# A gated block on one core: expert rows gathered by 48 gathers of 128 rows in place of 64 of 96

## The chip, the cores and the metric

The kernel runs on one core of a Trainium2 chip. The metric is device microseconds (us) of one execution, as the median of several runs; the profile comes from one more execution of the same program. TensorE is called PE, VectorE DVE, ScalarE ACT, GpSimd POOL, and SyncE SP. "L451" is line 451 of the kernel before.

## The reference

The block adds a cross attention and a mixture of 64 experts to the input, each behind a gate. Here it is cut to the part that the change touches.

```python
def _L0_ffn_ref(hidden_states, gate_weight, Wg, Wu, Wd, Sg, Su, Sd):
    K, NG, TG, C = (TOP_K, N_GROUP, TOPK_GROUP, CAPACITY)      # 6, 8, 3, 96
    x = hidden_states.reshape(-1, H)                            # 1024 x 256
    scores = jax.nn.softmax(x @ gate_weight.T, axis=-1)         # 1024 x 64
    ...
    topk_w, topk_i = jax.lax.top_k(tmp_scores, K)
    flat = topk_i.reshape(-1)
    oh = jax.nn.one_hot(flat, E, dtype=jnp.int32)
    pos = jnp.sum(jnp.cumsum(oh, axis=0) * oh, axis=-1) - 1
    slot = flat * C + jnp.minimum(pos, C - 1)
    tok = jnp.arange(T * K) // K
    buf = jnp.zeros((E * C, H), x.dtype).at[slot].set(x[tok]).reshape(E, C, H)
    g = jnp.einsum('ech,emh->ecm', buf, Wg)                     # M = 176
    u = jnp.einsum('ech,emh->ecm', buf, Wu)
    out = jnp.einsum('ecm,ehm->ech', jax.nn.silu(g) * u, Wd).reshape(E * C, H)
    yk = out[slot].reshape(T, K, H)
    y = jnp.sum(yk * topk_w[..., None], axis=1)
    shared = jax.nn.silu(x @ Sg.T) * (x @ Su.T) @ Sd.T
    return (y + shared).reshape(B, S, H)

x = x + tanh(g_xattn[0]) * xattn(layernorm(x), ctx_2048, ...)
x = x + tanh(g_ffn[0]) * _L0_ffn_ref(layernorm(x), ...)
```

Each expert has 96 slots of rows; a token goes to six experts.

## The kernel before

The program is written by hand for each engine; semaphores tie the engines together, and each engine runs its own list in order. Up to about 99 us it does the attention. From there to about 128 us it chooses experts: DVE finds the best six per token, sorts the tokens of every expert (L959 to L970), and PE puts the sorted lists together (L1329, L1332) into `slots`, a tile of 96 slots by 64 experts. Beside this PE computes the shared expert, whose last step is `shared_early` (L1309).

Then comes the loop over the 64 experts. For expert e the work goes round the engines as follows.

- POOL gathers the 96 rows of e from the `table` in HBM (`gather`, L451) into one of eight buffers `gx`. The row numbers are the column e of `gidx`, which DVE makes from `slots` (L981, semaphore `idx_done`). Gather e+8 waits until PE has transposed the rows of e (`gT_psum`).
- PE transposes them in two pieces (`rows_across`, L1340), DVE copies them to one of two buffers `gxT` (L987), PE multiplies them with the gate and up weights (`up`, L1349).
- ACT applies silu (L626), DVE multiplies (L991), PE transposes the hidden rows (`hidden_across`, L1357 and L1358), DVE copies (L995), PE multiplies with the down weights for two experts at once (`down`, L1366 and L1369).
- ACT copies the result into one of eight buffers `orow` (`rows_out`, L633), and POOL scatters the 96 rows to HBM (`scatter`, L455).

POOL's list sets the order of its two kinds of indirect DMA: at its step e it issues gather e+8 and then scatter e-4 (L462 to L469). PE's list in its step e is `up(e)`, `hidden_across(e-2)`, `rows_across(e+2)`, and in even steps `down` of experts e-4 and e-3 (L1375 to L1382). SP loads the expert weights, sixteen experts ahead; each pair of loads waits for a `down` (L333). After the loop the six rows of each token are read back, weighted and added (from about 325 us).

Of the kernel before, what the change touches and what calls it, by code (L numbers as in the profile page):

```python
# [56 lines left out]
GBUF = 8  # L57
OBUF = 8
# [11 lines left out]
def gated_block(nc, a, out):  # L70
# [3 lines left out]
    with ctx:  # L74
# [32 lines left out]
        for _ in range(2):  # L107
# [26 lines left out]
        gx = [cut(D, CAP) for _ in range(GBUF)]  # L134
# [34 lines left out]
        parity = slotc[:, 2 + 2 * EXPERTS:]  # L169
        tokv = xn[:, 0:4].rearrange("p b h -> p (b h)").rearrange("p (i t) -> p i t", i=2)  # L170
# [22 lines left out]
        gxT = [cut(KC * CAP).rearrange("p (k t) -> p k t", k=KC) for _ in range(2)]  # L193
# [25 lines left out]
        gidx = sb("gidx", [CAP, EXPERTS], u32)  # L219
        sidx = sb("sidx", [CAP, EXPERTS], u32)  # L220
# [46 lines left out]
        gT_psum, gxT_done, up_psum, silu_done, hid_done, hidT_psum, hidT_done, down_psum, orow_done, sidx_done = [  # L267
            sem(n) for n in ("gT_psum", "gxT_done", "up_psum", "silu_done", "hid_done", "hidT_psum", "hidT_done", "down_psum",
# [94 lines left out]
        def _(pool):  # L363
# [95 lines left out]
            for e in range(GBUF):  # L459
                gather(e)  # L460
# [208 lines left out]
        def _(dve):  # L669
# [310 lines left out]
            link(v.tensor_tensor(slots, slots, empty[:], ALU.add))  # L980
            v.tensor_scalar(gidx[:], slots, -1.0 / RANK, T + 0.4, ALU.mult, ALU.add).then_inc(idx_done, 1)  # L981
# [3 lines left out]
            def rows_across(e):  # L985
                dve.wait_ge(gT_psum, e + 1)
                v.tensor_copy(gxT[e % 2], bank[e % 2][:, 0:KC * CAP].rearrange("p (k t) -> p k t", k=KC)).then_inc(gxT_done, 1)  # L987
# [30 lines left out]
            for e in range(2):  # L1018
                rows_across(e)
# [468 lines left out]
```

## Time and profile before

| what | value |
|---|---|
| median of 3 runs | 351.21 us (348.94 to 353.45) |
| the profiled execution's own time | 353.78 us |
| its span, first to last instruction | 351.9 us |
| mean granted clock of PE | 0.952 |
| PE, DVE, ACT, POOL busy | 294.3, 173.8, 111.6, 167.7 us |

The span is the time between the first and the last instruction; the execution's own time is 1.9 us longer than that. "Busy" counts the time in which an engine works on an instruction; POOL's indirect DMAs count as POOL's time while POOL writes their descriptors, not while the data moves. In the timeline a row gives start, duration, engine, line, operation and tiles, the number of instructions merged, and in brackets the idle time before it with what ended it. "remote" is a release that the trace can't put down to an instruction, and "issue" a wait for nothing that it shows. The windows view gives the busy time of each engine in a stretch.

### The profile page before, as it was taken

The page shows a single profiled execution, that of the slowest core. Times are in us where ns is not written, and L with a number is a line of the kernel's source. Part 1 is how long each engine was busy: PE and PEld are TensorE (multiplying, and loading weights), DVE is VectorE, ACT ScalarE, POOL GpSimd, SP SyncE. Part 2 cuts the span into 40 slices and gives each one's busy share as a digit, 9 for nine tenths or more (in the row PEclk, how much of TensorE's full clock was granted, in tenths as well). Part 3 has the DMA queues.
Part 4 walks back from the last instruction along what each step waited for, and adds up shares of the span by engine and source line. Part 5 has one row for each costly group of instructions (what it writes and reads, how often), then busy time and mean ns, then how long its engine had stood idle before and what let it go on. Part 6 is the DMA issues. An engine that isn't in the chain of part 4 may idle for free.

```text
span 351.9 us, 5682 instructions
## 1 busy us (share of the span) xinstructions
PE 294.3 (84%) x1981; PEld 180.2 (51%) x1982; DVE 173.8 (49%) x535; ACT 111.6 (32%) x276; POOL 167.7 (48%) x200
## 2 busy tenths in 40 slices
PE   0999779888898987399897797779788979989896
PEld 0455557666554674255454454335444545556675
DVE  2598346895888964314244334334331333233363
ACT  0692334667543251022122112211222323243101
POOL 7506001447406247346776575557556655644300
PEclk9999978999999999679999999999899889999969
DMA  7999910000692002156886697679668775213895
GB/s 219 373 352 383 407 60 2 3 5 2 242 352 87 0 21 81 46 169 207 300 277 218 201 317 228 217 246 307 200 219 295 213 268 199 78 47 79 296 380 180
DMA packets 29649, 68.40 MB, mean 194 GB/s; under 512 B 4630, under 2 KB 11958, under 8 KB 28982
## 3 DMA queue, kind: packets, MB, share of 16 engines
q1 hardware_dynamic: 21840, 54.41, 45.3%
q0 software_dynamic: 6144, 12.59, 11.1%
q10 hardware_dynamic: 1638, 1.05, 1.0%
q8 instruction: 16, 0.26, 0.3%
q14 instruction: 11, 0.09, 0.1%
HBM read 53.09 MB, written 14.94 MB: 193 GB/s over the span
## 4 chain that ended last, share of the span: by engine, by line
PE 63%; another core or an unknown queue 11%; DVE 11%; issue 7%; ACT 4%; DMA 2%; POOL 1%; SPq 0%; DVEq 0%; POOLq 0%
PE psum L1349 16%; PE psum L1366 6%; PE psum L1058 5%; PE psum L1369 4%; PE psum L1404 4%; PE psum L1340 3%; PE psum L1110 3%; PE psum L1123 3%; PE psum L1253 3%; DVE scratch L961 2%; PE psum L1139 2%; DVE order L960 2%; PE psum L1357 2%; PE psum L1064 2%
## 5 line engine op out<-in xcount | busy, mean ns | idle before, releaser
L1349 PE MATMUL psum<-stream,rows 128*96 128x352 f32 x256 | 91.1, 479 | 6.3 <-issue 4.6
L455 POOL DMA_INDIRECT parts<-ctxT,sidx x64 | 59.9, 935 | 61.4 <-ACT ctxT L633 47.8
L995 DVE COPY rows<-psum 128x192 f32<-128x192 f32 x64 | 22.8, 357 | 106.8 <-remote 50.5
L451 POOL DMA_INDIRECT scratch<-table,gidx x64 | 60.6, 947 | 23.4 <-issue 16.2
L1349 PEld LDWEIGHTS psum<-stream,rows 128*96 128x96 f32 x256 | 37.1, 165 | 36.6 <-issue 20.0
L633 ACT ACTIVATE ctxT<-psum 96x256 f32<-96x256 f32 x64 | 20.8, 375 | 82.6 <-remote 47.5
L1357 PE MATMUL psum<-ident,rows 96*128 96x96 f32 x64 | 16.9, 264 | 24.0 <-DVE rows L995 18.3
L1366 PE MATMUL psum<-stream,rows 128*96 128x256 f32 x128 | 36.4, 410 | 0.0
L1357 PEld LDWEIGHTS psum<-ident,rows 96*128 96x128 f32 x64 | 9.2, 144 | 41.0 <-issue 36.0
L987 DVE COPY rows<-psum 128x192 f32<-128x192 f32 x64 | 22.4, 350 | 15.7 <-PE psum L1340 11.6
L626 ACT ACTIVATE rows<-psum 96x176 f32<-96x176 f32 x43 | 13.3, 314 | 49.5 <-remote 27.4
L766 DVE TENSOR_REDUCE rowmax<-psum 128x8 f32<-128x1024 f32 x16 | 19.0, 1219 | 9.3 <-PE psum L1110 9.3
L1369 PE MATMUL psum<-stream,rows 48*96 48x256 f32 x128 | 22.9, 436 | 0.0
L1340 PE MATMUL psum<-ident,scratch 96*128 96x96 f32 x128 | 21.9, 254 | 0.6 <-DMA scratch<-table,gidx 0.6
L1366 PEld LDWEIGHTS psum<-stream,rows 128*96 128x96 f32 x128 | 20.1, 178 | 4.3
L1253 PE MATMUL psum<-ctxT,sgu 128*128 128x512 f32 (+1 forms) x48 | 21.6, 595 | 0.0
L561 ACT ACTIVATE stream<-psum 128x1024 f32<-128x1024 f32 x16 | 16.1, 1024 | 10.5 <-PE psum L1127 10.5
L410 POOL TENSOR_SCALAR xn<-xq,ors 128x256 f32<-128x256 f32 x7 | 3.4, 481 | 32.4 <-DVE ors L800 32.3
L1058 PE MATMUL psum<-ctxT,scratch 128*128 128x512 f32 x16 | 10.0, 793 | 8.3 <-DMA ctxT<-ctxT_in 8.3
L1358 PE MATMUL psum<-ident,rows 96*48 96x96 f32 x64 | 16.2, 254 | 0.0
L1340 PEld LDWEIGHTS psum<-ident,scratch 96*128 96x128 f32 x128 | 15.2, 146 | 1.4 <-DMA scratch<-table,gidx 0.7
L1369 PEld LDWEIGHTS psum<-stream,rows 48*96 48x96 f32 x128 | 8.4, 167 | 12.7 <-issue 12.7
(210 smaller groups left out, 458.6 us busy)
## 6 DMA issues: line engine op xcount, KB each, us to landing
stream<-wmain_in SPq DMA_DIRECT2D x64, 480.0 KB
parts<-zeros SPq DMA_DIRECT2D x1, 6144.0 KB, 28.2
stream<-parts SPq DMA_DIRECT2D x5, 1024.0 KB, 6.9
stream<-wrem_in SPq DMA_DIRECT2D x32, 112.0 KB
x<-x_in SPq DMA_DIRECT2D x2, 512.0 KB, 6.4
ctxT<-ctxT_in SPq DMA_DIRECT2D x2, 512.0 KB, 7.9
table<-rows SPq DMA_DIRECT2D x8, 128.0 KB, 8.7
scratch<-table,gidx POOLq DMA_INDIRECT x64
```

The source lines that it names most:

```text
L451: g.indirect_dma_start(gx[e % GBUF], None, table, bass.IndirectOffsetOnAxis(gidx[:, e:e + 1], 0)).then_inc(got_rows[e % GBUF], 16)
L455: g.indirect_dma_start(parts, bass.IndirectOffsetOnAxis(sidx[:, e:e + 1], 0), orow[e % OBUF], None).then_inc(out_done[e % OBUF], 16)
L633: s.activation(orow[e % OBUF], bank[4 + e % 2][0:CAP, 0:D], ACT.Copy).then_inc(orow_done, 1)
L987: v.tensor_copy(gxT[e % 2], bank[e % 2][:, 0:KC * CAP].rearrange("p (k t) -> p k t", k=KC)).then_inc(gxT_done, 1)
L995: v.tensor_copy(hidT[e % 4], bank[6][:, 0:2 * CAP]).then_inc(hidT_done, 1)
L1058: last = t.matmul(bank[UNIT_BANK[u]][:], w, src[:, k, 512 * h:512 * h + 512], start=(k == 0), stop=(k == KC - 1))
L1253: last = t.matmul(bank[2 * (u % 2) + i][0:n], sgu[:, k, i, m0:m0 + n], hT[:, k, 512 * h:512 * h + 512], start=(k == 0), stop=(k == KC - 1))
L1340: last = t.transpose(bank[e % 2][:, CAP * k:CAP * k + CAP], gx[e % GBUF][:, P * k:P * k + P], ident[0:CAP, 0:CAP])
L1349: last = t.matmul(bank[UP_BANK[e % (LAG + 1)]][0:CAP, 0:WG], gxT[e % 2][:, k], wgu[slot][:, k], start=(k == 0), stop=(k == KC - 1))
L1357: t.transpose(bank[6][:, 0:CAP], hid[e % (LAG + 1)][:, 0:P], ident[0:CAP, 0:CAP])
L1366: t.matmul(bank[4 + e % 2][0:CAP, 0:D], hidT[e % 4][:, 0:CAP], wdn[main_slot(e)], start=True, stop=False)
L1369: last = t.matmul(bank[4 + e % 2][0:CAP, 0:D], hidT[e % 4][rows_at, CAP:2 * CAP], wrem[slot][rows_at], start=False, stop=True)
```

## The change

Four experts have 4 x 96 = 384 slots, which is three times 128. The new kernel gathers these 384 rows by three gathers of 128 rows, so a gather holds rows of two experts: all 96 of one and 32 of the next, 64 and 64, or 32 and 96. The row numbers must then stand on 128 partitions in the new order. PE moves them: seven small products of `slots` with pieces of the identity (`SHIFTS`) write a 128 x 48 tile, and DVE turns it into `fetch`, the new table of row numbers, in one instruction. `gidx` is still made, but in the loop's first step. The transposed rows of four experts stand side by side in one buffer `gxT` of 384 columns; `up` takes its 96 columns from there. The first shared-down product is split so that the seven products can stand in it.

```diff
+FOUR = 4 * CAP
+PER4 = FOUR // P
+GATHERS = EXPERTS // 4 * PER4
+SHIFTS = ((0, 0, 0, 96, 0), (0, 1, 0, 32, 96), (1, 1, 32, 96, 0), (1, 2, 0, 64, 64), (2, 2, 64, 96, 0), (2, 3, 0, 32, 32), (2, 3, 32, 96, 64))
+def gathers_for(e):
+    return PER4 * (e // 4) + min(e % 4 + 1, PER4)
...
-        gx = [cut(D, CAP) for _ in range(GBUF)]
+        gx = [cut(D) for _ in range(GBUF)]
+        gxT = xn[:, 4:7].rearrange("p b h -> p (b h)").rearrange("p (k t) -> p k t", k=KC)
-        gxT = [cut(KC * CAP).rearrange("p (k t) -> p k t", k=KC) for _ in range(2)]
+        fetch = sb("fetch", [P, PER4, EXPERTS // 4], u32)
...
-            def gather(e):
-                g.indirect_dma_start(gx[e % GBUF], None, table, bass.IndirectOffsetOnAxis(gidx[:, e:e + 1], 0)).then_inc(got_rows[e % GBUF], 16)
+            def gather(n):
+                q, j = n // PER4, n % PER4
+                g.indirect_dma_start(gx[n % GBUF], None, table, bass.IndirectOffsetOnAxis(fetch[:, j, q:q + 1], 0)).then_inc(got_rows[n % GBUF], 16)
...
             for e in range(EXPERTS + BEHIND):
-                if e + GBUF < EXPERTS:
-                    pool.wait_ge(gT_psum, e + 1)
-                    gather(e + GBUF)
+                n = PER4 * (e // 4) + e % 4
+                if e % 4 < PER4 and n + GBUF < GATHERS:
+                    pool.wait_ge(gT_psum, n + 1)
+                    gather(n + GBUF)
...
-            link(v.tensor_tensor(slots, slots, empty[:], ALU.add))
-            v.tensor_scalar(gidx[:], slots, -1.0 / RANK, T + 0.4, ALU.mult, ALU.add).then_inc(idx_done, 1)
+            v.tensor_tensor(slots, slots, empty[:], ALU.add).then_inc(slots_done, 1)
+            dve.wait_ge(slot_psum, 2)
+            v.tensor_scalar(fetch[:].rearrange("p j q -> p (j q)"), bank[1][:, 256:256 + GATHERS], -1.0 / RANK, T + 0.4, ALU.mult, ALU.add).then_inc(idx_done, 1)
...
-                v.tensor_copy(gxT[e % 2], bank[e % 2][:, 0:KC * CAP].rearrange("p (k t) -> p k t", k=KC)).then_inc(gxT_done, 1)
+                v.tensor_copy(gxT[:, :, P * (n % PER4):P * (n % PER4) + P], bank[n % 2][:, 0:KC * P].rearrange("p (k t) -> p k t", k=KC)).then_inc(gxT_done, 1)
...
-            shared_early(2)
-            shared_early(3)
+            split = SD_PAIRS[2][0]
+            shared_part(split, (0, 1))
+            pe.wait_ge(slots_done, 1)
+            for j, i, s0, s1, p0 in SHIFTS:
+                last = t.matmul(bank[1][p0:p0 + s1 - s0, 256 + 16 * j:256 + 16 * j + 16], ident[0:CAP, s0:s1], slots[:, i:EXPERTS:4], start=True, stop=True)
+            last.then_inc(slot_psum, 1)
+            shared_part(split, (2,)).then_inc(sd_psum, 1)
+            for b in SD_PAIRS[2][1:] + SD_PAIRS[3]:
+                shared_part(b, range(3)).then_inc(sd_psum, 1)
...
-                    last = t.transpose(bank[e % 2][:, CAP * k:CAP * k + CAP], gx[e % GBUF][:, P * k:P * k + P], ident[0:CAP, 0:CAP])
+                    last = t.transpose(bank[n % 2][:, P * k:P * k + P], gx[n % GBUF][:, P * k:P * k + P], ident[:])
...
-                pe.wait_ge(gxT_done, e + 1)
+                pe.wait_ge(gxT_done, gathers_for(e))
-                    last = t.matmul(bank[UP_BANK[e % (LAG + 1)]][0:CAP, 0:WG], gxT[e % 2][:, k], wgu[slot][:, k], start=(k == 0), stop=(k == KC - 1))
+                    last = t.matmul(bank[UP_BANK[e % (LAG + 1)]][0:CAP, 0:WG], gxT[:, k, CAP * (e % 4):CAP * (e % 4) + CAP], wgu[slot][:, k], start=(k == 0), stop=(k == KC - 1))
...
                 if e + 2 < EXPERTS:
-                    rows_across(e + 2)
+                    for n in range(gathers_for(e + 1), gathers_for(e + 2)):
+                        rows_across(n)
```

On POOL, where the loop begins, the list before reads as follows (`parts<-ctxT,sidx` is a scatter, `scratch<-table,gidx` a gather).

```order
L451 DMA scratch<-table,gidx 96x256 [waits idx_done,table_out]
L451 DMA scratch<-table,gidx 96x256 x7
L451 DMA scratch<-table,gidx 96x256 [waits gT_psum,parts_zero]
L451 DMA scratch<-table,gidx 96x256 [waits gT_psum] x4
L455 DMA parts<-ctxT,sidx 12352x256 [waits orow_done,sidx_done]
L451 DMA scratch<-table,gidx 96x256 [waits gT_psum]
L455 DMA parts<-ctxT,sidx 12352x256 [waits orow_done]
```

The last two rows repeat to the end of the gathers: one gather, one scatter. On the same engine and place the list now reads (L463 is the gather, L467 the scatter):

```order
L463 DMA scratch<-table,fetch 128x256 [waits idx_done,table_out]
L463 DMA scratch<-table,fetch 128x256 x7
L463 DMA scratch<-table,fetch 128x256 [waits gT_psum,parts_zero]
L463 DMA scratch<-table,fetch 128x256 [waits gT_psum] x3
L467 DMA parts<-ctxT,sidx 12352x256 [waits orow_done,sidx_done]
L463 DMA scratch<-table,fetch 128x256 [waits gT_psum]
L467 DMA parts<-ctxT,sidx 12352x256 [waits orow_done]
L463 DMA scratch<-table,fetch 128x256 [waits gT_psum]
L467 DMA parts<-ctxT,sidx 12352x256 [waits orow_done] x2
```

Twelve gathers in place of thirteen stand ahead of the first scatter, and then three gathers in place of four stand between four scatters; every fourth pair of scatters has no gather between.

On PE, where the slots are put together, the list before reads:

```order
L1332 MATMUL psum<-ident,scratch 96x64 [waits last_done]
L1332 MATMUL psum<-ident,scratch 96x64
L1306 MATMUL psum<-sdn,scratch 128x256 [waits sact_done]
L1306 MATMUL psum<-sdn,scratch 128x256 x11
L1340 MATMUL psum<-ident,scratch 128x96 [waits got_rows0]
```

And now (L1347 is the old L1332, L1355 the shared-down product, L1362 the seven products that move slots, L1370 the transposes of gathered rows):

```order
L1347 MATMUL psum<-ident,scratch 96x64 [waits last_done]
L1347 MATMUL psum<-ident,scratch 96x64
L1355 MATMUL psum<-sdn,scratch 128x256 [waits sup_done,sact_done]
L1355 MATMUL psum<-sdn,scratch 128x256
L1362 MATMUL psum<-scratch,ident 96x16 [waits slots_done]
L1362 MATMUL psum<-scratch,ident 32x16
L1362 MATMUL psum<-scratch,ident 64x16 x2
L1362 MATMUL psum<-scratch,ident 32x16 x2
L1362 MATMUL psum<-scratch,ident 64x16
L1355 MATMUL psum<-sdn,scratch 128x256 x10
L1370 MATMUL psum<-ident,scratch 128x128 [waits got_rows0]
```

Two of the twelve shared products stand ahead of a new wait on DVE (`slots_done`), then the seven small ones, then the other ten.

## Rows read from the trace of the kernel before

**Rows 1.** The page, part 1: busy us, share of the span, instructions.

```profile
PE 294.3 (84%) x1981; PEld 180.2 (51%) x1982; DVE 173.8 (49%) x535; ACT 111.6 (32%) x276; POOL 167.7 (48%) x200
```

**Rows 2.** Windows: us, each engine's busy us (instructions), granted clock, DMA share, GB/s.

```profile
164.12:297.73 133.61, 111.93 (x530) 62.36 (x531) 48.81 (x150) 29.71 (x101) 83.15 (x88) 0.96 0.75 246
297.73:308.39 10.66, 10.15 (x51) 5.57 (x49) 3.56 (x12) 3.49 (x13) 6.52 (x7) 1.00 0.22 65
```

**Rows 3.** Timeline of ACT: the copies of two experts' results, four times.

```profile
164.12 0.65 ACT L633 ACTIVATE ctxT<-psum 96x256 f32<-96x256 f32 x2 [1.92 <-remote]
...
212.71 0.65 ACT L633 ACTIVATE ctxT<-psum 96x256 f32<-96x256 f32 x2 [5.40 <-remote]
...
224.82 0.65 ACT L633 ACTIVATE ctxT<-psum 96x256 f32<-96x256 f32 x2 [4.00 <-remote]
...
297.73 0.65 ACT L633 ACTIVATE ctxT<-psum 96x256 f32<-96x256 f32 x2 [3.52 <-remote]
```

**Rows 4.** Timeline of POOL, one period of the loop.

```profile
213.37 0.94 POOL L455 DMA_INDIRECT parts<-ctxT,sidx  x1 [2.53 <-ACT ctxT L633]
214.61 0.92 POOL L451 DMA_INDIRECT scratch<-table,gidx  x1 [0.31 <-issue]
...
222.02 0.92 POOL L451 DMA_INDIRECT scratch<-table,gidx  x1 [0.30 <-PE psum L1340]
225.48 0.94 POOL L455 DMA_INDIRECT parts<-ctxT,sidx  x1 [2.53 <-ACT ctxT L633]
```

**Rows 5.** Timeline of PE in that period.

```profile
215.24 1.42 PE L1349 MATMUL psum<-stream,rows 128*96 128x352 f32 x4
...
219.31 0.68 PE L1369 MATMUL psum<-stream,rows 48*96 48x256 f32 x4
219.91 1.42 PE L1349 MATMUL psum<-stream,rows 128*96 128x352 f32 x4
...
225.43 0.27 PE L1357 MATMUL psum<-ident,rows 96*128 96x96 f32 x1 [1.56 <-DVE rows L995]
```

**Rows 6.** Timeline of POOL, the period in which the gathers run out.

```profile
298.38 0.94 POOL L455 DMA_INDIRECT parts<-ctxT,sidx  x1 [2.06 <-ACT ctxT L633]
...
305.80 0.94 POOL L455 DMA_INDIRECT parts<-ctxT,sidx  x1 [0.30 <-issue]
309.05 0.94 POOL L455 DMA_INDIRECT parts<-ctxT,sidx  x1 [2.31 <-ACT ctxT L633]
```

**Rows 7.** Groups by line and form: busy us, mean ns of one, idle before.

```profile
L451 POOL DMA_INDIRECT scratch<-table,gidx x64 | 60.6, 947 | 23.4 <-issue 16.2 <-DVE gidx L981 4.1 <-PE psum L1340 2.7
...
L987 DVE COPY rows<-psum 128x192 f32<-128x192 f32 x64 | 22.4, 350 | 15.7 <-PE psum L1340 11.6 <-remote 3.8 <-DVE scratch L1005 0.2
L1340 PE MATMUL psum<-ident,scratch 96*128 96x96 f32 x128 | 21.9, 254 | 0.6 <-DMA scratch<-table,gidx 0.6
...
L966 DVE TENSOR_TENSOR x<-psum,x 128x256 f32<-128x256 f32 x8 | 2.9, 415 | 2.2 <-PE psum L1306 2.2
...
L1235 PE MATMUL psum<-ident,rows 128*128 128x128 f32 x16 | 2.5, 278 | 0.1
```

**Rows 8.** Timeline of PE where the slots are put together.

```profile
126.21 0.50 PE L1332 MATMUL psum<-ident,scratch 128*96 128x64 f32 x4
126.55 5.41 PE L1306 MATMUL psum<-sdn,scratch 128*128 128x256 f32 x24
```

**Rows 9.** The chain that ended last, 126 to 136 us: start, us, what.

```profile
127.26 0.23 DVE scratch L980
...
127.52 0.20 DVE gidx L981
...
128.58 1.18 POOL scratch L451
...
132.68 0.38 PE psum L1340 x2
133.06 0.10 issue
133.17 1.40 PE psum L1349 x4
134.56 0.17 PE psum L1340 x2
```

More of the change, by code:

```diff
@@ L266, in gated_block @@
             sem(n) for n in ("sg_psum", "sgate_done", "sact_done", "sd_psum", "base_done")]
-        gT_psum, gxT_done, up_psum, silu_done, hid_done, hidT_psum, hidT_done, down_psum, orow_done, sidx_done = [
-            sem(n) for n in ("gT_psum", "gxT_done", "up_psum", "silu_done", "hid_done", "hidT_psum", "hidT_done", "down_psum",
+        slots_done, gT_psum, gxT_done, up_psum, silu_done, hid_done, hidT_psum, hidT_done, down_psum, orow_done, sidx_done = [
+            sem(n) for n in ("slots_done", "gT_psum", "gxT_done", "up_psum", "silu_done", "hid_done", "hidT_psum", "hidT_done", "down_psum",
                              "orow_done", "sidx_done")]
@@ L458, in _ @@
             pool.wait_ge(idx_done, 1)
-            for e in range(GBUF):
-                gather(e)
+            for n in range(GBUF):
+                gather(n)
             pool.wait_ge(parts_zero, 16)
             for e in range(EXPERTS + BEHIND):
-                if e + GBUF < EXPERTS:
-                    pool.wait_ge(gT_psum, e + 1)
-                    gather(e + GBUF)
+                n = PER4 * (e // 4) + e % 4
+                if e % 4 < PER4 and n + GBUF < GATHERS:
+                    pool.wait_ge(gT_psum, n + 1)
+                    gather(n + GBUF)
                 if e == BEHIND:
@@ L1001, in row_step @@
                 if i == 0:
-                    link(v.scalar_tensor_tensor(out=empty[:], in0=slots, scalar=0.0, in1=spare[0:CAP], op0=ALU.is_equal, op1=ALU.mult))
-                    dve.wait_ge(idx_done, 1)
+                    v.scalar_tensor_tensor(out=empty[:], in0=slots, scalar=0.0, in1=spare[0:CAP], op0=ALU.is_equal, op1=ALU.mult)
+                    link(v.tensor_scalar(gidx[:], slots, -1.0 / RANK, T + 0.4, ALU.mult, ALU.add))
                     link(v.scalar_tensor_tensor(out=slots, in0=gidx[:], scalar=float(RANK), in1=slots, op0=ALU.mult, op1=ALU.add))
@@ L1017, in _ @@
             ROW_STEPS = 4
-            for e in range(2):
-                rows_across(e)
+            for n in range(gathers_for(1)):
+                rows_across(n)
             for e in range(EXPERTS):
@@ L1334, in _, with shared_part, rows_across @@
             pe.wait_ge(sact_done, 6)
-            shared_early(2)
-            shared_early(3)
-            def rows_across(e):
-                pe.wait_ge(got_rows[e % GBUF], 16 * (e // GBUF + 1))
+            pe.wait_ge(sup_done, 6)
+            def shared_part(b, chunks):
+                for c in chunks:
+                    m0, n = SCH[c]
+                    last = t.matmul(bank[SD_AT[b][0]][:, SD_AT[b][1]:SD_AT[b][1] + D], sact[0:n, c * T + P * b:c * T + P * b + P], sdn[0:n, c], start=(c == 0), stop=(c == 2))
+                return last
+            split = SD_PAIRS[2][0]
[7 more added lines that the diff above has]
+                shared_part(b, range(3)).then_inc(sd_psum, 1)
+            def rows_across(n):
+                pe.wait_ge(got_rows[n % GBUF], 16 * (n // GBUF + 1))
                 for k in range(KC):
-                    last = t.transpose(bank[e % 2][:, CAP * k:CAP * k + CAP], gx[e % GBUF][:, P * k:P * k + P], ident[0:CAP, 0:CAP])
+                    last = t.transpose(bank[n % 2][:, P * k:P * k + P], gx[n % GBUF][:, P * k:P * k + P], ident[:])
                 last.then_inc(gT_psum, 1)
@@ L1370, in down @@
                 last.then_inc(down_psum, 1)
-            for e in range(2):
-                rows_across(e)
+            for n in range(gathers_for(1)):
+                rows_across(n)
             pe.wait_ge(base_done, TILES)
@@ L1379, in _ @@
                 if e + 2 < EXPERTS:
-                    rows_across(e + 2)
+                    for n in range(gathers_for(e + 1), gathers_for(e + 2)):
+                        rows_across(n)
                 if e % 2 == 0 and e >= LAG + 2:
```

5 lines of the change are left out of this document (3 added, 2 removed).

## Prediction

> **What bounds the kernel now.** I read the page first, then the windows, then the timelines of ACT, POOL and PE in the loop. PE is busy for 84% of the span and POOL for 48% [rows 1]; by that alone a change that spares POOL gathers would be worth nothing. But the shares are means over stages, and the loop over the experts, more than half of the span, looks different. There the reader is to see a period. ACT's copies of results come in pairs of pairs, and every second one waits long for a "remote" release: from 164.12 (experts 4 and 5) to 297.73 us (experts 48 and 49) there are 44 experts in 133.61 us, or 11 periods of four experts with 12.15 us each [rows 3].
>
> In one such period POOL runs eight indirect DMAs end to end, four scatters and four gathers. From 214.61 to 222.02 us there are six steps, so one step takes 1.235 us, of which 0.92 to 0.94 are the instruction and 0.30 the way to the next. Then POOL stands still: the scatter at 225.48 waited 2.53 us for ACT [rows 4]. So 12.11 us (213.37 to 225.48) are 8 x 1.235 = 9.88 us of POOL's list and 2.23 us of pause.
>
> PE would be quicker. Where nothing holds it, two experts take 4.67 us (from the up products at 215.24 to those at 219.91), so four take 9.34 us, and 12.15 us is no pace that its work asks for [rows 5]. In the windows PE is busy for 111.9 of 133.6 us there, and the granted clock is 0.96 [rows 2]. The down products of a pair end at 219.99 us by the timeline, but ACT takes them only at 224.82 us, after 4.00 us of waiting [rows 3, 5]. What holds them back the trace doesn't name; it shows only that the release comes when POOL has already gone idle, so that POOL, ACT and PE go round in one ring.
>
> The best evidence on what sets the period is a period in which the gathers run out. It has four scatters and three gathers (the scatter at 305.80 is the seventh), and lasts from 298.38 to 309.05, which is 10.67 us: 7 x 1.235 = 8.65 us and a pause of 2.02 us [rows 6]. One gather less, and the period is 1.45 us shorter. The changed kernel makes this the rule: three gathers for four scatters in all periods.
>
> **The change part by part.**
>
> *Gathers in the loop.* A period loses one step of 1.235 us, but the three gathers left carry 128 rows each and may cost more. The trace has one size alone, 96 rows with a mean of 947 ns [rows 7]. From below, a gather costs the same for any number of rows (extra x = 0); from above, it grows with the rows, 0.92 x 32/96 = 0.31 us. The nearest rows are the two indirect DMAs themselves, and a gather and a scatter, which read and write opposite memories, cost nearly the same, 0.92 and 0.94 us [rows 4], which speaks for a large fixed part and a small one per row; I choose x = 0.10 us, a third of the proportional price. The period is then 12.15 - 1.235 + 3 x 0.10 = 11.22 us, and 11 periods give back 11 x 0.935 = 10.3 us. The ends are 11 x 1.235 = 13.6 us and 11 x 0.305 = 3.4 us.
>
> The Trainium skill, DMA: Bandwidth & Descriptors, section "Anatomy of one DMA — SWDGE (gpsimd) path", says of this path that writing descriptors is a small part of a DMA's fixed cost, and "You can emit a lot of descriptors before the incremental cost shows up". No row here shows two sizes; by that rule x would be 0 and the whole sum -13.3 us (1.5 - 13.6 - 1.2) in place of -8.8 us.
>
> *Transposes and copies.* PE has 96 transposes of 128 columns in place of 128 of 96, so the same 12,288 columns; one lasts 278 ns in place of 254 [rows 7], and two follow on each other in 0.17 us [rows 9]. 128 x 0.085 = 10.9 us become 96 x 0.113 = 10.9 us: nothing. DVE has 48 copies of 256 columns, at most 415 ns each by the nearest instruction from PSUM, in place of 64 of 350 ns: 19.9 us for 22.4 us [rows 7], and DVE waits for most of the loop, so this is worth nothing either. If the cover were gone it would be 2.5 us in my favour. The number of loop steps between a transpose and the product that uses it stays two, and the one buffer of four experts costs no wait, since PE's own order puts each overwriting transpose behind the products that read its columns.
>
> *The way to the first gather.* This lies on the chain. Before, DVE ends `slots` at 127.49 us and the row numbers at 127.72 us; the first gather starts at 128.58 us [rows 9]. Now PE comes between. Its four shared products ahead of the new wait (two in the list, each two records in the trace) take 4 x 5.41/24 = 0.90 us from 126.55, so until 127.45 us, in time for `slots` [rows 8]. The seven small products are 14 records; the nearest are the four of L1332, 0.50 us from the first to the last and 0.34 us from the first to the next product [rows 8], so 0.085 to 0.125 us each, 1.2 to 1.75 us in all. With 0.1 us for each handing over and 0.2 us for DVE's instruction, the row numbers stand at about 129.2 us, 1.5 us later. Behind the waiting DVE instruction stand the eight additions of the shared expert, behind the waiting PE its ten other shared products, and both move by the same 1.4 us; the first up product (133.17 us now [rows 9]) waits for them and for the gather alike, so it comes 1.5 us later, not 3. Twelve gathers of 1.335 us stand ahead of the first scatter in place of thirteen of 1.235 us: 16.0 us for 16.1 us, nothing (1.2 us less at x = 0, 2.5 us more at x = 0.31).
>
> *The rest.* `gidx` moves into the loop's first step, one DVE instruction of 0.2 us beside PE's work. At the end the gathers run out three experts earlier, so the pause at 309 us [rows 6] may come earlier or not at all: 0 to -2 us, of which I take nothing.
>
> *Sum.* +1.5 - 10.3 = -8.8 us. The profiled execution, 353.78 us, would become 345.0 us. It was 2.6 us above the median of the runs shown, 351.21 us; taken from the median the sum gives 342.4 us, and that is my forecast. A change within 2%, here 7.0 us, can hardly be told from none, so faster means below 344.2 us and slower above 358.2 us. The forecast's own range goes from x = 0 with 1.2 us less ahead of the first scatter and 2 us less at the end (1.2 - 13.6 - 1.2 - 2 = -15.6 us, 335.6 us) to x = 0.31 with its longer start (1.75 + 2.5 - 3.4 = +0.9 us, 352.1 us).
>
> **The rivals.**
>
> *The period isn't POOL's.* What releases ACT at 224.82 us is "remote", so the ring may be timed by something that the gathers don't touch, and POOL would merely pause longer. For it: the shorter period of [rows 6] also falls after the weight loads, when the DMA share is 0.22 in place of 0.75 [rows 2]. Against it: what the period lost there, 1.45 us, is close to one step of POOL, and its pause stayed as it was. Time: only the start is left, 351.2 + 1.5 = 352.7 us.
>
> *The pause goes too.* POOL's seven steps, 7 x 1.235 + 3 x 0.10 = 8.95 us, are below PE's 9.34 us for the first time. If the pause comes of POOL being the slower, it vanishes, and the loop runs at PE's pace: 11 x (12.15 - 9.34) = 30.9 us less, 1.5 more: 321.8 us. Against it: in [rows 6] POOL needed 8.65 us, and paused 2.02 us all the same.
>
> *The wide gathers cost more than they spare (the slower side).* In POOL's loop three gathers replace four. At x = 0.41 us, that is 1.33 us for a gather, a period is as long as before; at x = 0.60 it is 0.57 us longer. With eleven periods (6.2 us), twelve gathers ahead of the first scatter (12 x 0.60 - 1.235 = 6.0 us) and the start (1.5 us) the time would be 364.9 us. It decides from x = 0.30 on, where the three terms (-3.7, +2.4, +1.5 us) make about zero, and is over 2% from x = 0.45 (+1.3, +4.2, +1.5 us). For it: the very first gather, 1.18 us [rows 9], shows that the price isn't a constant. Against it: if all of the 0.92 us were price per row, 32 rows more would cost 0.31 us, so x = 0.45 asks for rows that get dearer.
>
> **How the numbers follow.** The forecast gets 0.56, the foreign period 0.20, the vanishing pause 0.12, the dear gathers 0.12. Of the forecast's own range (335.6 to 352.1 us around 342.4) about two thirds lie below 344.2 us: 0.36, and with the vanishing pause 0.48 for faster. Three quarters of the dear gathers are over 2%: 0.09 for slower. The rest is 0.43 for the same. The range of 333 to 353 us holds the forecast with a little room and the foreign period; it leaves out the vanishing pause and most of the dear gathers, about 0.2. The forecast itself is 342.4 us, with 336 to 352 us as its own range.
>
> **What would show it.** POOL's timeline should show periods of seven DMAs, three of them gathers of 1.0 to 1.05 us, and a pause of about 2.2 us; ACT's copies for four experts should come every 11.2 us. The row numbers should stand near 129.2 us and the first up product at 134.7 us. A gather above 1.23 us would make x wrong; a period of 12.1 us with a pause above 3 us would make the foreign period right; copies every 9.4 us would make me wrong on the pause.

## The result, and the profile after

The changed kernel takes 334.72 us (median of 10 runs, 331.99 to 338.65), the kernel before 352.41 us (10 runs, 348.88 to 357.63). The ratio is 0.951, with a 95% interval of 0.945 to 0.956: 17.7 us less by the medians, 15.5 to 19.2 us by the interval. The forecast was 342.4 us, 8.8 us less. Direction and place were right, and about half of the size. The time lies within the stated range of 333 to 353 us, but 0.9 us below 335.6 us, where the forecast's own range ended.

The profiled execution took 332.17 us, with a span of 330.1 us and a mean granted clock of 0.995 (0.952 before). The page, part 1, as [rows 1]:

```profile
PE 284.9 (86%) x1963; PEld 173.3 (52%) x1964; DVE 173.6 (53%) x520; ACT 111.4 (34%) x276; POOL 152.8 (46%) x184
```

Five stretches show where the two profiles differ: to the first gather, to the first scatter, to the scatter of expert 48, to the last scatter, to the end. First the windows view of the kernel before, cut there (columns as in [rows 2]):

```profile
0.00:128.58 128.58, 106.38 (x1083) 69.20 (x1085) 91.87 (x283) 61.71 (x114) 47.24 (x72) 0.97 0.48 170
128.58:152.53 23.95, 16.38 (x67) 9.80 (x66) 8.19 (x31) 4.03 (x13) 12.25 (x13) 0.82 0.18 54
152.53:298.38 145.85, 123.92 (x588) 69.03 (x587) 52.41 (x162) 32.27 (x109) 90.61 (x96) 0.96 0.75 246
298.38:328.74 30.36, 29.03 (x179) 17.54 (x179) 9.94 (x33) 11.04 (x37) 16.66 (x18) 1.00 0.32 96
328.74:351.90 23.16, 18.55 (x72) 14.62 (x70) 11.45 (x28) 2.50 (x6) 0.92 (x1) 0.85 0.75 276
```

The same five of the changed kernel:

```profile
0.00:127.00 127.00, 104.54 (x1096) 68.04 (x1098) 92.88 (x283) 62.73 (x118) 46.95 (x73) 1.00 0.49 172
127.00:148.05 21.05, 16.06 (x67) 10.03 (x66) 8.87 (x31) 2.83 (x8) 11.62 (x12) 0.92 0.25 75
148.05:278.57 130.52, 118.25 (x555) 64.77 (x554) 50.32 (x148) 31.97 (x109) 79.71 (x84) 1.00 0.83 275
278.57:308.80 30.23, 30.05 (x179) 18.29 (x179) 10.06 (x32) 11.37 (x37) 13.65 (x15) 1.00 0.30 88
308.80:330.10 21.30, 15.98 (x73) 12.16 (x70) 11.45 (x28) 2.50 (x6) 0.91 (x1) 1.00 0.79 298
```

The reader should subtract line by line: -1.6, -2.9, -15.3, -0.1 and -1.9 us. The third line carries the change: the 48 experts that are served while gathers run. The first and the last line hold the same work in both kernels but for the moving of slots; there the granted clock differs (0.97 and 1.00, 0.85 and 1.00), and this has to be kept apart from the change. In the third line it differs too (0.96 and 1.00): before, PE was granted the lower of its two levels (0.50, 1.2 GHz) in three stretches of 3.4 us, from 249.7, 273.6 and 287.2 us, each behind 3.4 us in which it was busy for 1.45 to 1.68 us. The periods that hold them take 12.10, 12.18 and 12.25 us, the others 12.10 to 12.24 us, so the clock explains hardly anything of the 15.3 us.

POOL's timeline of one period, as [rows 4]:

```profile
213.23 0.90 POOL L467 DMA_INDIRECT parts<-ctxT,sidx  x1 [2.55 <-ACT ctxT L646]
214.45 0.99 POOL L463 DMA_INDIRECT scratch<-table,fetch  x1 [0.31 <-issue]
...
219.45 0.91 POOL L467 DMA_INDIRECT parts<-ctxT,sidx  x1 [0.30 <-issue]
220.67 0.98 POOL L463 DMA_INDIRECT scratch<-table,fetch  x1 [0.30 <-issue]
224.08 0.90 POOL L467 DMA_INDIRECT parts<-ctxT,sidx  x1 [2.44 <-ACT ctxT L646]
```

There are seven indirect DMAs and then an idle time of 2.44 us, 2.14 us beyond the usual 0.30. The eleven periods from 158.82 to 278.57 us take 10.89 us each (12.15 before, 11.22 forecast). The groups by line and form, as [rows 7]:

```profile
L467 POOL DMA_INDIRECT parts<-ctxT,sidx x64 | 58.9, 920 | 62.5 <-ACT ctxT L646 49.1 <-issue 13.4
L463 POOL DMA_INDIRECT scratch<-table,fetch x48 | 47.0, 979 | 19.7 <-issue 14.0 <-DVE fetch L995 5.4 <-PE psum L1370 0.3
L1001 DVE COPY xn<-psum 128x256 f32<-128x256 f32 x48 | 20.1, 418 | 25.5 <-PE psum L1370 13.3 <-remote 10.5 <-issue 1.8
L1370 PE MATMUL psum<-ident,scratch 128*128 128x128 f32 x96 | 18.7, 276 | 0.7 <-DMA scratch<-table,fetch 0.7
```

A gather of 128 rows takes 979 ns where one of 96 took 947. The copies and transposes have the durations that the forecast took from neighbours, 418 and 276 ns.

What POOL waits for is a late ACT, and ACT waits for PE. The timelines of PE and ACT in the same period, as [rows 5] and [rows 3]:

```profile
218.15 1.34 PE L1379 MATMUL psum<-stream,xn 128*96 128x352 f32 x4
```

```profile
216.62 0.65 ACT L646 ACTIVATE ctxT<-psum 96x256 f32<-96x256 f32 x2 [1.55 <-issue]
218.24 0.31 ACT L639 ACTIVATE rows<-psum 96x176 f32<-96x176 f32 x1 [0.97 <-issue]
223.22 0.31 ACT L639 ACTIVATE scratch<-psum 96x176 f32<-96x176 f32 x1 [4.67 <-remote]
223.44 0.64 ACT L646 ACTIVATE ctxT<-psum 96x256 f32<-96x256 f32 x2
```

The up product of expert 32 ends at 219.49 us by PE's timeline; ACT, which stands idle, takes it at 223.22 us, 3.7 us later, and the pair of down results right behind. "remote" in the forecast's [rows 3] was this: PE's work is done, and PE's release comes late. In the semaphore events that the trace holds of the loop only PE's are late: DVE's and ACT's come at most 0.02 us behind the end of their instruction, PE's by up to 6.5 us.

The way to the first gather, in the chain that ended last, as [rows 9]:

```profile
123.93 0.92 PE psum L1355 x4
124.85 1.05 PE psum L1362 x14
125.90 0.02 issue
125.92 0.22 DVE fetch L995
...
127.00 1.21 POOL scratch L463
...
131.77 1.31 PE psum L1379 x4
```

The 14 records of the small products take 1.05 us here. The row numbers stand at 126.14 us and the first up products start at 131.77 us, both 3 us ahead of the forecast's 129.2 and 134.7 us, since the work in front of them ended earlier at the higher clock (2.85 us earlier in three_of_four, below, than in the kernel before).

### The profile page after: what moved, and what is told of

Read it like the earlier page. It is cut to its first block, busy times and chain, and to the rows that moved or that the text cites. A ratio compares the mean times of both kernels' runs of the same rounds, so it can differ in the third digit from the quotient of the medians.

```text
span 330.1 us, 5615 instructions
## 1 busy us (share of the span) xinstructions
PE 284.9 (86%) x1963; PEld 173.3 (52%) x1964; DVE 173.6 (53%) x520; ACT 111.4 (34%) x276; POOL 152.8 (46%) x184
## 3 DMA queue, kind: packets, MB, share of 16 engines
q10 hardware_dynamic: 1638, 1.05, 1.0%
## 4 chain that ended last, share of the span: by engine, by line
PE 64%; DVE 11%; DMA 8%; issue 6%; another core or an unknown queue 4%; ACT 4%; POOL 1%; SPq 0%; ACTq 0%; DVEq 0%; POOLq 0%
PE psum L1379 21%; PE psum L1396 6%; PE psum L1073 5%; PE psum L1370 5%; PE psum L1399 4%; DMA stream<-parts 3%; PE psum L1125 3%; PE psum L1268 3%; PE psum L1387 3%; DVE scratch L974 3%; PE psum L1138 2%; DVE order L973 2%; PE psum L1079 2%; PE psum L1388 2%
## 5 line engine op out<-in xcount | busy, mean ns | idle before, releaser
L1379 PE MATMUL psum<-stream,xn 128*96 128x352 f32 x256 | 88.7, 470 | 6.0 <-issue 3.6
L467 POOL DMA_INDIRECT parts<-ctxT,sidx x64 | 58.9, 920 | 62.5 <-ACT ctxT L646 49.1
L1009 DVE COPY rows<-psum 128x192 f32<-128x192 f32 x64 | 22.9, 357 | 81.5 <-PE psum L1388 48.5
L463 POOL DMA_INDIRECT scratch<-table,fetch x48 | 47.0, 979 | 19.7 <-issue 14.0
L1379 PEld LDWEIGHTS psum<-stream,xn 128*96 128x96 f32 x256 | 37.0, 162 | 36.3 <-issue 17.7
L1396 PE MATMUL psum<-stream,rows 128*96 128x256 f32 x128 | 33.8, 387 | 0.0
L1001 DVE COPY xn<-psum 128x256 f32<-128x256 f32 x48 | 20.1, 418 | 25.5 <-PE psum L1370 13.3
L1387 PE MATMUL psum<-ident,rows 96*128 96x96 f32 x64 | 16.6, 259 | 10.7 <-DVE rows L1009 8.2
L1399 PE MATMUL psum<-stream,rows 48*96 48x256 f32 x128 | 21.8, 418 | 0.0
L1396 PEld LDWEIGHTS psum<-stream,rows 128*96 128x96 f32 x128 | 19.5, 166 | 3.7
L574 ACT ACTIVATE stream<-psum 128x1024 f32<-128x1024 f32 x16 | 16.1, 1024 | 9.9 <-PE psum L1142 9.9
L1370 PE MATMUL psum<-ident,scratch 128*128 128x128 f32 x96 | 18.7, 276 | 0.7 <-DMA scratch<-table,fetch 0.7
L639 ACT ACTIVATE scratch<-psum 96x176 f32<-96x176 f32 x21 | 6.6, 315 | 28.3 <-PE psum L1379 16.9
```

What stands on the lines that cost most here:

```text
L463: g.indirect_dma_start(gx[n % GBUF], None, table, bass.IndirectOffsetOnAxis(fetch[:, j, q:q + 1], 0)).then_inc(got_rows[n % GBUF], 16)
L467: g.indirect_dma_start(parts, bass.IndirectOffsetOnAxis(sidx[:, e:e + 1], 0), orow[e % OBUF], None).then_inc(out_done[e % OBUF], 16)
L1009: v.tensor_copy(hidT[e % 4], bank[6][:, 0:2 * CAP]).then_inc(hidT_done, 1)
L1370: last = t.transpose(bank[n % 2][:, P * k:P * k + P], gx[n % GBUF][:, P * k:P * k + P], ident[:])
L1379: last = t.matmul(bank[UP_BANK[e % (LAG + 1)]][0:CAP, 0:WG], gxT[:, k, CAP * (e % 4):CAP * (e % 4) + CAP], wgu[slot][:, k], start=(k == 0) ...
L1387: t.transpose(bank[6][:, 0:CAP], hid[e % (LAG + 1)][:, 0:P], ident[0:CAP, 0:CAP])
```

## The experiments

I held first that POOL's list, a step of about 1.24 us for each DMA and a pause, sets the period; the rival was that the period isn't POOL's.

**filler**: time on POOL without a DMA (FILL is 464, `busy` a tile of weights).

```diff
+                if e % 4 == PER4 and BEHIND <= e < EXPERTS - 12:
+                    ...
+                    g.tensor_tensor(zeros[0:CAP, 0:FILL], busy, busy, ALU.add).then_inc(fill_done, 1)
```

> The changed kernel with one addition of 96 x 464 elements on POOL (about 1.2 us, no DMA) put where every fourth gather stood, 12 of them in the loop. If POOL's list sets the period by its time (my theory), the period goes back from 10.89 to about 12.1 us, and the time from 334.7 to about 348 us. If only the number of indirect DMAs counts, or the pause of 2.2 us is a wait for something else that the addition can hide in, the period stays at 10.9 us and the time at 334 to 336 us.

Measured: 333.49 us (4 runs), ratio 0.949 (0.942 to 0.956): as the changed kernel. POOL's timeline:

```profile
199.97 0.92 POOL L469 DMA_INDIRECT parts<-ctxT,sidx  x1 [1.77 <-ACT ctxT L652]
200.91 1.04 POOL L484 TENSOR_TENSOR zeros<-sdn 96x464 f32<-96x464 f32 x1
202.12 0.92 POOL L469 DMA_INDIRECT parts<-ctxT,sidx  x1 [0.16 <-issue]
...
212.96 0.98 POOL L465 DMA_INDIRECT scratch<-table,fetch  x1 [0.30 <-issue]
215.69 0.92 POOL L469 DMA_INDIRECT parts<-ctxT,sidx  x1 [1.75 <-ACT ctxT L652]
```

The pauses shrink to 1.45 us beyond the 0.30, and twelve experts (199.97 to 232.15 us) take 32.2 us, 10.7 us for four (12.1 by my theory, which falls): POOL had the time to spare.

**small_gather**: the same place, with a DMA.

```diff
-                    g.tensor_tensor(zeros[0:CAP, 0:FILL], busy, busy, ALU.add).then_inc(fill_done, 1)
+                    g.indirect_dma_start(zeros[0:32, 0:D], None, table, bass.IndirectOffsetOnAxis(fetch[0:32, 0, 0:1], 0)).then_inc(fill_done, 16)
```

> The run filler with an indirect gather of 32 rows into a tile that nothing reads, in place of the addition: same place, same 12 times. The new theory: a period is the number of its indirect DMAs times about 1.52 us (12.15/8 before, 10.62/7 and 10.64/7 in two runs), whatever POOL's time and the rows are. Then the eighth DMA brings the period back to 12.15 to 12.4 us and the time to about 350 us. If POOL has room for one more step of 1.2 us, as the addition showed, and a DMA of 32 rows is no more than such a step, the period stays at 10.9 us and the time at 334 us. If rows are what counts, a quarter of a gather makes it 11.3 us and 339 us.

Measured: 348.91 us (4 runs), ratio 0.987 (0.977 to 0.997). POOL's timeline:

```profile
204.75 0.92 POOL L468 DMA_INDIRECT parts<-ctxT,sidx  x1 [2.33 <-ACT ctxT L650]
205.99 0.88 POOL L482 DMA_INDIRECT zeros<-table,fetch  x1 [0.32 <-issue]
...
213.43 0.97 POOL L464 DMA_INDIRECT scratch<-table,fetch  x1 [0.30 <-issue]
216.72 0.93 POOL L468 DMA_INDIRECT parts<-ctxT,sidx  x1 [2.32 <-ACT ctxT L650]
```

An instruction that is shorter than the addition (0.88 for 1.04 us) and moves a quarter of the rows costs 15 us more, and the intervals of the two runs lie apart: the period is 11.97 us. The number of DMAs counts, not POOL's time and not the rows.

**three_of_four**: the kernel before with seven gathers and scatters a period.

```diff
-                if e + GBUF < EXPERTS:
+                if e + GBUF < EXPERTS and e % 4 < 3:
...
-                pe.wait_ge(got_rows[e % GBUF], 16 * (e // GBUF + 1))
+                pe.wait_ge(got_rows[e % GBUF], 16 * (e // GBUF + 1 if e % 4 < 3 else 1))
```

> The kernel before, without the gather of every fourth expert from expert 11 on, and without the wait for it; those experts work on the rows of an earlier one. Gathers of 96 rows, no moving of slots. If a period is POOL's steps and a pause, it is 12.15 - 1.235 = 10.9 us here too, and the time is 352.4 - 11 x 1.235 - 1.2 (one gather less ahead of the first scatter) = about 337.6 us; set against the changed kernel it then gives what the moving of slots and the 32 rows more cost together: with 1.3 us at the start and 3 x 0.06 us a period it should even be about 3 us below it. If the period isn't POOL's, it stays at 12.1 us and the time near 352 us.

Measured: 331.54 us (4 runs), ratio 0.940 (0.933 to 0.947), 6 us below what I expected; periods of 10.58 to 10.75 us between 169.68 and 276.14 us. It also prices the start: in its profile the clock is full between 46 and 58 us, as in the changed kernel's, and its first gather starts at 125.73 us where the changed kernel's starts at 127.00. Moving the slots costs 1.27 us. The runs below with a full clock in that stretch agree: 127.09 to 127.18 us with the slots moved (wait_on_dve, behind6, paced128), 125.66 us without (paced_before).

**wait_on_dve**: another engine's semaphore.

```diff
-                    pool.wait_ge(gT_psum, n + 1)
+                    pool.wait_ge(gxT_done, n + 1)
```

> The changed kernel, where a gather waits for DVE's copy of the rows that its buffer held (gxT_done) in place of PE's transpose (gT_psum). The trace shows PE's semaphores coming up to 6.5 us late while POOL's list runs, from the ninth gather on, the first one that waits for PE. If gathers that wait on PE's semaphore hold PE's releases back, the lags go, the pause of 2.2 us shrinks to under 0.7 us, the period comes near 9.4 us, and the time to about 319 us. If the lags come of what POOL's DMAs do and not of what they wait for, period and time stay at 10.9 and 334.7 us.

Measured: 330.70 us (4 runs), ratio 0.938 (0.929 to 0.948). The late releases stay, so what a gather waits for isn't their cause, and the theory behind this run falls. The period is 10.6 us all the same. ACT's timeline shows one difference:

```profile
222.09 0.65 ACT L646 ACTIVATE ctxT<-psum 96x256 f32<-96x256 f32 x2 [4.68 <-remote]
```

Here ACT takes the down results first. In the changed kernel it takes a silu first (223.22 us above) and the results 0.22 us later, for which POOL waits. The interval touches that of the changed kernel, so the 4 us between the medians aren't settled.

**no_weights**: no weight transfers beside the gathers.

```diff
-            with sp.Fori(0, LAPS) as lap:
-                ...
-                pe.wait_ge(got_main[slot], 16 * loads * (e // (2 * RING) + 1))
+                pe.wait_ge(got_main[slot], 16 * loads)
```

> The changed kernel without the loads of expert weights in the loop (experts 16 to 63 work with the weights of the first 16). If the pause and the late releases of PE come of the weight transfers beside POOL's gathers, both go: the period falls to between 8.7 us (POOL's seven steps) and 9.4 us (PE), and the time to about 318 us. If POOL's list and its own DMAs make them, the period stays near 10.9 us, the time within 3 us of 334.7 us.

Measured: 330.41 us (4 runs), ratio 0.941 (0.937 to 0.946). The chains of seven DMAs repeat after 10.56 to 10.66 us (193.88 to 215.10 us), and PE's releases are late here too, as ACT's timeline shows, 10.00 us behind the chain's start at 193.88 us:

```profile
203.88 0.65 ACT L634 ACTIVATE ctxT<-psum 96x256 f32<-96x256 f32 x2 [3.33 <-remote]
```

The weights aren't the cause.

By then one number stood out. Take the start of a chain of DMAs on POOL, and the moment at which ACT or DVE, whichever is first, takes up the last work that PE's releases held back:

| kernel, place | DMAs in the chain (rows) | chain starts | last held work taken | per DMA |
|---|---|---|---|---|
| before, first gathers | 13 (96) | 128.58 | 147.12 | 1.43 |
| before, loop | 8 (96) | 213.37 | 224.82 | 1.43 |
| changed, first gathers | 12 (128) | 127.00 | 144.16 | 1.43 |
| changed, loop | 7 (96, 128) | 213.23 | 223.22 | 1.43 |
| three_of_four, loop | 7 (96) | 212.26 | 222.24 | 1.43 |
| wait_on_dve, loop | 7 (96, 128) | 212.13 | 222.09 | 1.42 |
| small_gather, loop | 8 (32, 96, 128) | 204.75 | 216.06 | 1.41 |

So the second theory: each indirect DMA leaves 1.43 us of something behind, POOL issues one in 1.21 to 1.29 us, and PE's releases stand behind the backlog. It isn't the data of the first gathers that pile up: by the trace's packet records the rows of the second have moved 2.46 us behind its issue (130.97 us) and those of the twelfth 2.35 us behind (143.37 us), before the release at 144.16 us. A period is the number of its DMAs times 1.43 us, and 0.66 us (0.86 in the period shown of the changed kernel) from the release to the next scatter: 8 x 1.43 + 0.66 = 12.1 us, 7 x 1.43 + 0.86 = 10.9 us.

The run filler bears it out. Its chain of ten DMAs from 199.97 us has an addition right behind the first one, so the second DMA comes 2.15 us later, when by the theory the first has left nothing behind. The last release should then come after 2.15 + 9 x 1.43 = 15.02 us (14.30 without the gap); DVE and ACT take up its work 14.97 and 15.06 us behind the start:

```profile
215.03 0.65 ACT L652 ACTIVATE ctxT<-psum 96x256 f32<-96x256 f32 x2 [1.22 <-remote]
```

**three_scatters**: six DMAs a period.

```diff
-                if e >= BEHIND:
+                if e >= BEHIND and (e % 4 < PER4 or e >= EXPERTS - OBUF + BEHIND):
                     scatter(e - BEHIND)
```

(The waits for the scatters that are left out go too, and one more DMA ahead of the loop zeroes 64 rows.)

> The run wait_on_dve without the scatter of every fourth expert (3, 7, up to 55): their rows are missing from the result. Six indirect DMAs a period. At 1.52 us for each they take 9.12 us, less than PE's 9.34 us, so the period comes to about 9.4 us, PE's late releases go almost wholly, POOL's pause is what is left of PE's time (about 1.9 us), and the time is about 331 - 11 x 1.22 = 317 us. If it is POOL's steps and a fixed pause of 2.2 us, the period is 9.7 us with late releases as before, and the time about 321 us. If something else holds the loop, it stays at 10.6 us.

Measured: 325.66 us (4 runs), ratio 0.925 (0.919 to 0.932). The period is mostly 9.4 or 10.35 us, on average 10.1 us (151.24 to 272.27 us are twelve), so neither 9.4 us nor 9.7 us, and the time is 5 to 9 us longer than the two that I expected. POOL and ACT:

```profile
201.73 0.92 POOL L471 DMA_INDIRECT parts<-ctxT,sidx  x1 [3.15 <-ACT ctxT L650]
...
207.97 0.97 POOL L467 DMA_INDIRECT scratch<-table,fetch  x1 [0.31 <-issue]
212.07 0.92 POOL L471 DMA_INDIRECT parts<-ctxT,sidx  x1 [3.13 <-ACT ctxT L650]
```

```profile
210.30 0.31 ACT L643 ACTIVATE rows<-psum 96x176 f32<-96x176 f32 x1 [2.59 <-remote]
```

The held release comes at 210.30 us, 8.57 us or 6 x 1.43 behind the start: the rule holds. What I had overlooked, it seems, is that PE loses time to the hold even where the DMAs together take less than its work; no run separates this.

**behind6**: slack in the ring.

```diff
-BEHIND = 4
+BEHIND = 6
```

> The run wait_on_dve with the scatter six experts behind in POOL's list in place of four (BEHIND = 6), so that POOL asks for each result two experts later and has two gathers more ahead of the first scatter. If the pause is the delay of a ring (POOL waits for ACT, ACT for PE, PE for rows), the slack takes it away: period near 9.4 us, time about 318 us. If each indirect DMA costs 1.52 us wherever it waits, the period stays at 10.6 us, and the time at 329 to 334 us.

Measured: 333.70 us (6 runs, 328.35 to 339.23), ratio 0.950 (0.942 to 0.958). Four experts still take 10.7 us (175.87 to 197.18 us are eight experts, 21.3 us). More slack between the engines gives nothing back, so the pause is no delay of a ring.

**paced64, paced128, paced96**: wait_on_dve with a small addition behind each gather and each scatter of the experts up to 47. (The wait for `parts_zero` moves ahead of the first gather.)

```diff
+            def pace():
+                ...
+                g.tensor_tensor(zeros[0:CAP, 0:FILL], busy[:, 0:FILL], busy[:, 0:FILL], ALU.add).then_inc(fill_done, 1)
...
             def gather(n):
                 ...
+                pace()
...
             def scatter(e):
                 ...
+                if e < EXPERTS - 16:
+                    pace()
```

> The run wait_on_dve with a small addition on POOL (96 x 64 elements, by the 1.0 us of 96 x 464 in the run filler an estimated 0.3 us) behind each gather and each scatter of the experts up to 47, so that a step of POOL takes about 1.4 to 1.45 us in place of 1.21 and 1.29. The theory: PE's last held release came 1.42 to 1.46 us times n behind the start of every chain of n DMAs (n = 4 to 13, 32 to 128 rows), so the DMAs leave a backlog of about 0.2 us each that PE's releases wait behind. Without backlog there is nothing to wait behind: the late releases go, the period is POOL's seven steps, 10.0 to 10.3 us, and the time about 325 us although POOL works longer. If the releases are held for as long as POOL issues DMAs, whatever the pace, a period is seven steps and the 1.9 us behind them, 11.9 us, and the time about 345 us.

> As paced64 with 96 x 128 elements (an estimated 0.4 us), steps of about 1.5 to 1.6 us. By the backlog the releases come on time and the period is POOL's seven steps alone, 10.6 to 10.9 us, without a pause; time 330 to 334 us. If releases are held while POOL issues DMAs: 12.6 us, about 352 us.

> As paced64 and paced128 with 96 x 96 elements, steps of about 1.46 and 1.52 us. It lies between the two: no pause, hardly a late release, four experts every 10.4 to 10.7 us, 324 to 329 us. If the gain of the paced kernels was the clock of their runs and not the pace, it shows the time of wait_on_dve, 331 us.

Measured: 329.57 us (4 runs, ratio 0.928, 0.920 to 0.937), 325.66 us (6 runs, 0.926, 0.919 to 0.932) and 325.13 us (6 runs, 0.921, 0.916 to 0.925). The first came out above the 325 us that I expected, the second below the 330 to 334 us, the third as expected. POOL works longer (191.3 us in paced96, 152.8 in the changed kernel), and all three are faster than the changed kernel; against wait_on_dve (0.929 to 0.948) only the interval of paced96 lies apart. POOL and ACT in paced96:

```profile
180.88 0.35 POOL L470 TENSOR_TENSOR zeros<-sdn 96x96 f32<-96x96 f32 x1
181.40 0.92 POOL L479 DMA_INDIRECT parts<-ctxT,sidx  x1 [0.17 <-issue]
...
182.86 1.00 POOL L474 DMA_INDIRECT scratch<-table,fetch  x1 [0.16 <-issue]
```

```profile
176.46 0.65 ACT L660 ACTIVATE ctxT<-psum 96x256 f32<-96x256 f32 x2 [1.55 <-PE psum L1413]
181.25 0.65 ACT L660 ACTIVATE ctxT<-psum 96x256 f32<-96x256 f32 x2 [1.55 <-PE psum L1413]
185.81 0.65 ACT L660 ACTIVATE ctxT<-psum 96x256 f32<-96x256 f32 x2 [1.55 <-PE psum L1413]
```

A step is 1.46 us (181.40 to 182.86) or 1.54. Here ACT takes the pairs every 4.56 or 4.79 us, each right after PE: this is PE's own pace of 9.34 us for four, which neither kernel shows in its loop. From about 205 us on PE is far enough ahead to wait for POOL, whose list then sets the time. From the first gather to the last scatter it is 170.7 us in paced96, 177.5 in wait_on_dve, 181.8 in the changed kernel.

But the loop itself gains nothing. The windows to the first scatter, to the scatter of expert 48 and to the last scatter, of wait_on_dve:

```profile
127.18:148.31 21.13, 16.20 (x67) 10.03 (x66) 8.84 (x31) 2.83 (x8) 11.61 (x12) 0.92 0.25 75
148.31:275.78 127.47, 116.38 (x560) 65.86 (x559) 51.42 (x149) 31.86 (x109) 79.73 (x84) 1.00 0.82 282
275.78:304.69 28.91, 28.79 (x174) 17.58 (x175) 9.80 (x31) 11.27 (x37) 13.65 (x15) 1.00 0.30 92
```

The same three of paced96:

```profile
129.94:148.30 18.36, 17.46 (x84) 11.05 (x82) 10.86 (x36) 3.48 (x10) 16.19 (x24) 1.00 0.39 122
148.30:277.33 129.03, 123.04 (x598) 70.70 (x598) 53.27 (x156) 37.53 (x122) 113.38 (x168) 1.00 0.83 272
277.33:300.60 23.27, 18.70 (x120) 10.96 (x121) 6.41 (x19) 6.34 (x21) 13.66 (x15) 1.00 0.42 127
```

The 48 experts in the middle take 129.0 us for 127.5. What pacing gives lies at the two ends: 2.8 us ahead of the first scatter, where PE is held less and keeps its full clock (1.00 for 0.92), and 5.6 us behind the scatter of expert 48, by which time PE has done more of its work (598 records in the middle for 560). By the semaphore events PE's updates come up to 6.4 us late in wait_on_dve, still up to 2.5 us in paced96, and at most 0.02 us in paced128. But paced128 has steps of 1.51 and 1.59 us, so POOL's seven take 10.8 us by themselves, and its middle takes 131.4 us. paced64, with steps of 1.41 to 1.49 us, has long instructions now and then (the gather at 202.37 us took 1.60 us); its updates are still up to 6.4 us late, and its middle takes 129.1 us. No run with seven DMAs brought four experts below 10.4 us on average from the first scatter to that of expert 48.

**paced_before**: the same pacing, 96 x 96, in the kernel before (the diff is that of paced96, on line 451 and 455).

> The kernel before (64 gathers of 96 rows) with an addition of 96 x 96 elements behind every gather and every scatter of the experts up to 47, a step of about 1.46 us, and gathers that wait for DVE's copy. If each indirect DMA costs about 1.44 us however it is spaced, pacing takes away PE's late releases and POOL's pause but not the bound: eight steps of 1.46 us and now and then 0.65 us more, 11.7 to 12.2 us for four experts, and 345 to 351 us in all, with the early loop a few us quicker. Then what the changed kernel gains is the number of DMAs. If the late releases themselves were the cost, and the number of DMAs only their occasion, pacing brings the kernel before near the changed one, 336 us or less.

Measured: 346.97 us (4 runs), ratio 0.985 (0.979 to 0.992). From the first gather to the last scatter it is 196.3 us, 200.2 without pacing. Pacing, with gathers that wait for DVE's copy, gives about 1.5%. From the first gather to the first scatter the profile is 4.6 us shorter, from there to the scatter of expert 48 only 1.0 us. The changed kernel under the same pacing (paced96) has a ratio of 0.921: what it has ahead is the number of its DMAs.

## Why the prediction was right, and where it fell short

*The bound* was found in the right place. POOL is busy for less than half of the span, and still its DMAs set the loop's pace; one DMA less in four experts shortens the period, and the rival of a foreign period (352.7 us) and the dear gathers (364.9 us) are out. The pause stayed, at 2.14 us for the 2.23 us of before, so the rival without a pause (321.8 us) is out for this kernel too. That the time fell into 333 to 353 us is in part luck: it lies beyond the best case of the forecast's own terms (-15.6 us), and the range had 2.6 us of room below that.

*The mechanism* was half right. "POOL's list and a pause" fits the period of before and is not what sets it: filler lengthens the list and leaves the period. Nor do POOL, ACT and PE lose the time to a ring, as the prediction has it: behind6 gives the ring slack and leaves the period. The 12.15 us are not 8 x 1.235 + 2.23 but about 8 x 1.43 + 0.66. The first sum splits the same time as POOL spends it, the second as the runs with more and fewer DMAs show it to go.

*The step that failed* is the term of the loop: "The period is then 12.15 - 1.235 + 3 x 0.10 = 11.22 us, and 11 periods give back 11 x 0.935 = 10.3 us." A DMA less is worth 1.43 us and not 1.235, the 32 rows more cost nothing (x = 0, since the time of POOL's instruction, 32 ns more, doesn't count), and the later copy on ACT takes 0.20 us back: 1.23 us, with 1.26 us measured, and 11 periods give 13.9 us. The right price stood in the prediction itself: "One gather less, and the period is 1.45 us shorter" in [rows 6] (1.44 us by its 12.11 and 10.67 us, 1.48 by the mean of 12.15). A natural experiment of the trace was read, and then a price put together from parts was used in its place. The Trainium skill's rule in DMA: Bandwidth & Descriptors, section "Anatomy of one DMA — SWDGE (gpsimd) path", that many descriptors can be written before the cost shows, agrees with the traces here: 892 ns for 32 rows, 947 for 96, 979 for 128. The -13.3 us that the prediction worked out by it were nearer than the forecast.

*The number of periods* was wrong by one. Between the first scatter and the restart at 158.82 us lie the first four experts, which gain as well (12.24 us before, 10.77 now): 1.5 us.

*The first gathers* were taken as "16.0 us for 16.1 us, nothing". But PE's releases come free 12 x 1.43 in place of 13 x 1.43 us behind the first gather (17.16 for 18.54): 1.4 us. From there to the first scatter it is 3.9 us in place of 5.4, with a granted clock of 0.71 in place of 0.50 (0.50 is the lower of the two levels, 1.2 GHz, throughout). PE had waited before it, busy for 0.85 of 4.16 us (140.00 to 144.16) in the changed kernel and for 1.39 of 7.12 us (140.00 to 147.12) before. How much of these 1.5 us belongs to the change can't be said from one profile of each.

*The start* was right: 1.27 us for the 1.5 forecast. So were the transposes, the copies and the end (-0.1 us), all taken as nothing.

The sum from the measured terms is 1.3 - 1.4 - 15.3 - 0.1 = -15.5 us, and up to -17.0 us with the stretch ahead of the first scatter; the runs show -15.5 to -19.2 us. The other 4.7 us between the two profiles (-21.8 us) lie ahead of the first gather (-1.6 - 1.3) and behind the last scatter (-1.9), where the work is the same and the clock was not.

What the 1.43 us are stays open. The runs show that they go by the DMA, not by rows (32 to 128), by POOL's time, by the weight transfers or by what the DMA waits for, and that PE's releases stand behind them when the DMAs are issued faster. Whether the loop would come to 7 x 1.43 = 10.0 us without late releases isn't shown: at steps near 1.43 us (paced64) they stay, and where they go (paced128) POOL's list is as long as the old period.

## What to carry to other kernels

Where an engine that issues indirect DMAs back to back pauses for a release, divide the time from the chain's start to that release by the number of DMAs, and put a filler of the same length in the place of one of them, before taking the engine's own time as the bound. If it is the DMAs that cost, fewer and larger ones pay. Issuing them a little slower frees the held engine; here that paid at the two ends of the loop and not in it. And if the trace holds a stretch in which the change has already happened, its number is to be taken whole.

## What the runs showed of the hardware

- An indirect DMA on POOL has a price of 1.41 to 1.43 us, where its instruction takes 0.88 to 0.99 us and a step 1.21 to 1.29 us. Issued at that step, the DMAs hold back PE's releases by up to 6.5 us (the transposes that end at 137.62 us in the changed kernel release at 144.14 us).
- Spaced by 1.51 and 1.59 us (paced128), the DMAs hold none of PE's updates back by more than 0.02 us.
- Some of SP's weight loads are slower to issue in these stretches of the changed kernel: two instructions take 1.40 us at 205.86 us and 0.86 us at 212.75 us, after the releases. Others in such stretches are not (0.86 us at 215.55 us in the kernel before), and no run followed this up.
- Work added to the queue that seemed to set the loop's pace made the kernel faster: 96 additions of 0.39 us on POOL (37.3 us in all in paced96), and a ratio of 0.921, against 0.938 of wait_on_dve and 0.951 of the changed kernel.
